# First layer of an eight-batch cross-attention kernel: the maxima's transfers moved ahead in SyncE's order, their semaphore split in two, the exponential's scores one step later, and three quarters of the constants moved behind the first loads

## The chip, the cores and the metric

One core of one Trainium2 chip. The metric is the device time of one execution in microseconds; less is better. Three runs of the kernel before gave 1808.19, 1814.33 and 1818.41 us.

## The reference, cut to what matters

Two layers run one after the other on x and ctx, eight batches each. The change is in the first, which works on x and ctx as (8, 256, 512), with 16 heads of 16 rows each:

```
q = Wq x + bq;  k = Wk ctx + bk;  v = Wv ctx + bv          # 1x1 convolutions over 256 channels
attn = softmax(where(mask, (q * 16**-0.5) . k, -inf))       # per head, 512 x 512
mean = attn . v;   ex2 = attn . (v * v)
std  = sqrt(relu(ex2 - mean * mean))
out  = (instance_norm(x) * std + mean) * mask
```

The second layer is a self-attention, a cross-attention and an MLP with layer norms. Its code is not touched; its first steps run beside the end of the first layer.

## The kernel before, in words

**Groups, windows, steps.** The 16 heads of 8 batches make 32 groups of four heads (`GROUPS`, n = 0 to 31; four groups to a batch). Every engine runs a loop over windows w, of eight steps s each. Step N = 8w + s of TensorE makes the *scores* of one head pair and one block of 128 queries (`scores`, L501). VectorE reduces them to negative row maxima (`maxima`, L598). After a window, VectorE spreads the eight maxima of each block (`spread_maxima`), TensorE turns them (item "turn", L492, step 1 of the next window), ScalarE copies them out of PSUM (`take_turn`, L798), and SyncE copies them with four transfers into two rows of q's rows in the ring (`tops_in`, L366, 4 KB each). Only then can TensorE make the *turned* product (`turned(M)`, L510, keys on the partitions), which contains the maxima as a row times a constant row, so that ScalarE can take the exponential straight out of PSUM (`exponentials`, L770). TensorE then multiplies the probabilities by v, v*v and ones (`weighted`, L524). M = N - LAG with `LAG = 12`: the turned products of group n start in window n + 1, step 4. The wait for the maxima stands in front of the first of them, for all four transfers (L554).

**The ring.** `ring` holds q and k rows of four groups (`RING = 4`), split in high and low parts. ScalarE and VectorE make the parts (L791, L591), SyncE writes them to DRAM (`rows_out`, L332, three transfers) and loads them laid out for the products (`rows_in`, L357, and `first_rows_in`, L348, for group 0). The scores of window w wait for both loads of group w (`landed`). The rows also have 16 constant ones for each slot and half: `constants_out` (L304) writes them to DRAM, from `scrap` for q, once, and from `far` for k, once for each batch, as two transfers of 256 KB that cover all four slots. `constants_written` waits for them.

**SyncE's order** is written out by hand and each of its instructions waits in turn. In a window w (n = w - 2): at w%4==2 `shares_in` (the load of z, L400); `regroup(2n)`, six transfers of the results of two heads (L295, L298), after their eviction by ScalarE (`take_values`, L804, at step 0); `tops_in(w - 1)`; at w%4==2 `shares_out` (L404, L409) and `far_out` (L304); in odd w `rows_out("k")`, and the loads of q and k rows of group w + 1; at w%4==3 two loads of the inputs; `regroup(2n + 1)` after the second eviction at step 4; in odd w the loads of group w + 2; in even w `rows_out("q")`. VectorE inverts z at step 3 of w%4==2 (L655).

**Before the loop** SyncE issues the inputs, both kinds of constants, the rows of slot 0, their loads, `ident` (L382), `w0` for v and `bv0`, the rows of slot 1 and their loads. VectorE waits for `ident` and makes `ident_r` (L685) before its first maximum. TensorE fills time in window 0 with matmuls whose result is not read (`busy`, L531). Item "v" 0 (L487) comes at step 4 of window 0.

Of the kernel before, what the change touches and what calls it, by code (L numbers as in the profile page):

```python
# [7 lines left out]
F32 = mybir.dt.float32  # L8
# [10 lines left out]
D = 512  # L19
# [3 lines left out]
HG = 4  # L23
NG = NH // HG
QD = P // HG
HD0 = S // NH
# [8 lines left out]
DMA = 16  # L35
# [4 lines left out]
ROWS = 64  # L40
CONST = 32
# [43 lines left out]
def layer0(nc, d, g):  # L85

    GROUPS = NB * NG
    PAIRS = GROUPS // 2
    LAG = 12
    RING, PROBS, OUTS = 4, 4, 3  # L90
    FINISH = 5
    X, ident, row, moments, ps = g["X"], g["ident"], g["row"], g["moments"], g["ps"]
# [26 lines left out]
    with ExitStack() as ctx:  # L119
# [3 lines left out]
        def sem(name):  # L123
            return g["whole"].enter_context(nc.semaphore("l0_" + name))
# [56 lines left out]
        s_first_out = {name: sem("first_out_" + name) for name in "qk"}  # L181
        s_first_in = [sem(f"first_in{p}") for p in range(2)]
        s_out = {name: sem("rows_" + name) for name in "qk"}
        s_top = sem("top")
        s_ring = {name: [sem(f"ring_{name}{k}") for k in range(RING)] for name in "qk"}
        s_score = sem("score")
        s_max = sem("max")
# [92 lines left out]
    def sync(eng, lead):  # L280
# [17 lines left out]
                    eng.dma_start(dst[b % 2][at:at + HD0, G // 2, :], v_out[base + HD0 * j:base + HD0 * (j + 1), n % OUTS, :])\  # L298
                       .then_inc(s_re[n % OUTS], DMA)

        def constants_out(k, src, done):

            for i in range(2):
                eng.dma_start(d["rows0"][k].rearrange("s p (i r) t -> i r (s p) t", i=2)[i, CONST:CONST + HD0],  # L304
                              src[ROWS * i + CONST:ROWS * i + CONST + HD0, None, :].broadcast_to([HD0, 2 * RING, D]))\
                   .then_inc(done, DMA)

        def far_out(b):

            eng.wait_ge(s_far, b + 1)  # L310
            if b:
                for n in range(max(NG * (b - 1), 1), NG * b):
                    eng.wait_ge(s_ring["k"][n % RING], loads_of(n) * DMA)
                if b == 1:
                    for p in range(2):
                        eng.wait_ge(s_first_in[p], 2 * DMA)
            constants_out(1, far, s_far_out)

        def rows_out(name, m, slots=(0, 1)):

# [15 lines left out]
        def constants_written(name, n):  # L336

            if name == "q":
                eng.wait_ge(s_const, 2 * DMA)
            else:  # L340
                eng.wait_ge(s_far_out, 2 * DMA * (n // NG + 1))

        def first_rows_in(name, p):

# [16 lines left out]
        def tops_in(n):  # L361

            taken(eng, "turn", n)
            for h in range(HG):
                at = ROWS * (h % 2) + CONST + 1
                eng.dma_start(q_rows[at:at + 2, n % RING, h // 2, :].bitcast(F32),  # L366
                              top[2 * h:2 * h + 2, n % 2, :].bitcast(F32)).then_inc(s_top, DMA)

        bits = d["mask0"].rearrange("b o t -> o b t").broadcast_to([P, NB, D])
        eng.dma_start(c_in[:, 0, :, :], d["ctx"][0].rearrange("(h p) t -> p h t", p=P)).then_inc(s_first_c, DMA)  # L370
# [1 line left out]
        eng.dma_start(X[:, 0, :, :], d["x"][0].rearrange("(h p) t -> p h t", p=P)).then_inc(s_first_x, DMA)  # L372
        eng.dma_start(w0[:, :, 0:S], d["w0"][:, :, 0:S]).then_inc(s_wq, DMA)
        eng.wait_ge(s_one, 1)
        constants_out(0, scrap, s_const)
        far_out(0)
        rows_out("k", 0, (0,))
        rows_out("q", 0, (0,))
        for p in range(2):
            first_rows_in("k", p)  # L380
            first_rows_in("q", p)
        eng.dma_start(ident[:], d["ident"]).then_inc(s_ident, DMA)  # L382
        eng.dma_start(w0[:, :, 2 * S:], d["w0"][:, :, 2 * S:]).then_inc(s_wv, DMA)
        eng.dma_start(bv0[:], d["bv0"]).then_inc(s_wv, DMA)
        rows_out("k", 0, (1,))
        rows_out("q", 0, (1,))
        rows_in("k", 1)
        rows_in("q", 1)
        eng.dma_start(m_in[:, 1:, :], bits[:, 1:, :]).then_inc(s_bits, DMA)
# [21 lines left out]

        for w in range(GROUPS + 3):
            n, b, ahead = w - 2, w // NG - 1, w // 2 + 1
            if w % NG == 2 and b >= 0:
                shares_in(b)
            if 0 <= n < GROUPS:
                regroup(2 * n)
            if 0 <= w - 1 < GROUPS:
                tops_in(w - 1)
            lead(w, False)  # L420
            if w % NG == 2 and b >= 0:
                shares_out(b)
            if w % NG == 2 and b + 2 < NB:
                far_out(b + 2)
            if w % 2 and ahead < PAIRS:
                rows_out("k", ahead)
                rows_in("q", 2 * ahead)
                rows_in("k", 2 * ahead)
            if w % NG == 3 and b + 3 < NB:
                made(eng, "v", 2 * (b + 1) + 1)  # L430
                load(b + 3)
            if 0 <= n < GROUPS:
                regroup(2 * n + 1)
            if w % 2 and ahead < PAIRS:
                rows_in("q", 2 * ahead + 1)
                rows_in("k", 2 * ahead + 1)
            if w % 2 == 0 and ahead < PAIRS:
                rows_out("q", ahead)
            if w == GROUPS - 2:
                made(eng, "k", PAIRS - 1)  # L440
                for k in range(3):
                    eng.dma_start(g["w_raw"][:, :, D * k:D * (k + 1)], d["w_self"][:, :, D * k:D * (k + 1)])\
                       .then_inc(s_wself[k], DMA)
            lead(w, True)

    def tensor(eng, lead):
# [91 lines left out]
        for w in range(GROUPS + 2):  # L538
            for s in range(8):
                N = 8 * w + s  # L540
                M = N - LAG
                if w < GROUPS:
                    if w == 0 and s in (0, 4):
                        eng.wait_ge(s_first_in[s // 4], 2 * DMA)
                    if w and s == 0:
                        landed(eng, w)
                    if N >= 2:
                        eng.wait_ge(s_max, N - 1)
                    scores(N)
                if N < LAG:  # L550
                    busy((0, 0, 3, 2, 0, 8, 0, 7, 0, 0, 1, 1)[N], VB, k_rows[:, 0, 0, :])
                if 0 <= M < 8 * GROUPS:
                    if M % 8 == 0:
                        eng.wait_ge(s_top, HG * DMA * (M // 8 + 1))  # L554
                    if M:
                        eng.wait_ge(s_exp, M)
                    turned(M)
                if 0 <= M - 1 < 8 * GROUPS:
                    weighted(M - 1)
                lead(w, s, False)  # L560
                for x in items_at(w, s):
                    item(*x)
                lead(w, s, True)

    def vector(eng, lead):
# [66 lines left out]

        def squares_of_x(b, h):
            if b == 0 and h == 0:
                eng.wait_ge(s_const, 2 * DMA)
            eng.tensor_tensor_reduce(scrap[:], X[:, b, h, :], X[:, b, h, :], 1.0, 0.0,
                                     ALU.mult, ALU.add, sums[:, b, 1, h:h + 1]).then_inc(links.sem, 1)
            eng.wait_ge(links.sem, links.after())
# [126 lines left out]
    def scalar(eng, lead):  # L765
# [7 lines left out]
        def masks(b):  # L773

            eng.wait_ge(s_bits if b else s_first_bits, DMA)
            if b >= 3:
                eng.wait_ge(s_masked, SB * (b - 2))
            eng.activation(mask[b % 3][:], m_in[:, b, :], ACT.Copy).then_inc(s_mask, 1)
            if b:
                eng.wait_ge(s_far_out, 2 * DMA * b)  # L780
            eng.wait_ge(s_mask, b + 1)
            eng.activation(far[:], mask[b % 3][:], ACT.Identity, bias=row[:, FAR_OFF:FAR_OFF + 1],
                           scale=row[:, FAR_AT:FAR_AT + 1]).then_inc(s_far, 1)
# [10 lines left out]
        def take_turn(n):  # L794
            made(eng, "turn", n)
            if n >= 2:
                eng.wait_ge(s_top, HG * DMA * (n - 1))
            eng.activation(top[0:2 * HG, n % 2, :], ps[0:2 * HG, MB, :], ACT.Copy).then_inc(s_free, 1)  # L798

        def take_values(n):  # L800
# [42 lines left out]
        for w in range(GROUPS + 2):  # L843
            b = w // NG
            for s in range(8):
                M = 8 * w + s - LAG
                if w % 2 == 0 and s in (4, 7) and w // 2 + 1 < PAIRS:
                    high_of("q" if s == 4 else "k", w // 2 + 1)
                if 0 <= M < 8 * GROUPS:
                    exponentials(M)  # L850
                if s == 6 and w % NG == 1 and b + 1 < NB:
                    masks(b + 1)
                if s in (0, 4) and 0 <= w - 2 < GROUPS:
                    take_values(2 * (w - 2) + s // 4)
                if s == turn_step(w) and 0 <= w - 1 < GROUPS:
                    take_turn(w - 1)
                if w == 1 and s in (0, 1):
                    high_weights(s)
                if w % NG == 1 and b + 1 < NB:
                    if s == 2:  # L860
                        high_x(b + 1)
                    if s == 4:
                        high_context(b + 1)
                if s == 3 and w % NG == 3 and 0 <= b - 1 < LAST - 1:
                    mean_squared(b - 1)
                if s == 6 and w % NG == 3 and 0 <= b - 1 < LAST - 1:
                    roots(b - 1)
                if (w, s) == (GROUPS - 1, 1):
                    mean_squared(LAST - 1)
                if (w, s) == (GROUPS, 0):  # L870
                    roots(LAST - 1)
                lead(w, s)
# [1433 lines left out]
```

## Time and profile before

| | before |
|---|---|
| three runs, median (lowest to highest) | 1814.33 us (1808.19 to 1818.41) |
| profiled execution: time / span | 1805.06 us / 1803.3 us |
| mean granted TensorE clock | 0.974 |
| busy: TensorE / VectorE / ScalarE / GpSimd | 1657.7 / 1279.9 / 1065.6 / 342.6 us |
| first scores, last scores (L501) | 26.5 us, 664.9 us |
| last weighted product (L524) | 710 us |

Times in rows are microseconds from the start of the span. "q" behind an engine's name marks its instruction queue: SPq rows are the issues of transfers, with the time that issuing took. "[1.24 <-DMA ring<-top]" says how long the engine was idle before the row and what ended that; "issue" is written where the profile finds no instruction that did. The granted clock is a share of 2.4 GHz. In a row of several instructions (x2) the second number is from the start of the first to the end of the last.

### The profile page before, as it was taken

How to read it: one execution, taken by the hardware profiler on the slowest of the kernel's cores; microseconds unless marked ns; L12 is line 12 of the kernel's file. 1: busy time of each engine (PE TensorE's matmuls, PEld its weight loads, DVE VectorE, ACT ScalarE, POOL GpSimd, SP SyncE). 2: the span in 40 equal slices, each digit the busy share in tenths (PEclk: the TensorE clock that was granted, in tenths of full speed). 3: DMA queues.
4: the chain of work that ended last, by engine and by line, in shares of the span. 5: the costliest groups of instructions: out<-in, count | busy, mean ns of one | idle time of the engine just before them, and what ended most of it. 6: DMA issues, size and time to landing. Idle time of an engine off the chain costs nothing.

```text
span 1803.3 us, 30832 instructions
## 1 busy us (share of the span) xinstructions
PE 1657.7 (92%) x10589; PEld 1124.1 (62%) x10589; DVE 1279.9 (71%) x2758; ACT 1065.6 (59%) x2351; POOL 342.6 (19%) x435
## 2 busy tenths in 40 slices
PE   6988888898888888899999989999999899999999
PEld 3333333333333334788878877888888788888888
DVE  2766867777777765798999889999999763232322
ACT  1556666666665565777877878888878752121111
POOL 0001111302111123232232222233322130000000
PEclk8999999999999999899999999999999899999999
DMA  5444453444444332233223434333333340000000
GB/s 181 138 137 136 143 153 96 144 119 137 122 125 140 112 123 69 84 74 81 69 68 102 113 87 124 89 89 89 92 93 83 88 129 13 1 24 1 24 17 19
DMA packets 108891, 167.97 MB, mean 93 GB/s; under 512 B 23616, under 2 KB 39360, under 8 KB 108608
## 3 DMA queue, kind: packets, MB, share of 16 engines
q1 hardware_dynamic: 96720, 140.74, 27.4%
q0 software_dynamic: 9472, 20.99, 4.6%
q10 hardware_dynamic: 2544, 4.26, 0.8%
q8 instruction: 86, 1.41, 0.3%
q14 instruction: 69, 0.57, 0.1%
HBM read 72.06 MB, written 34.60 MB: 59 GB/s over the span
## 4 chain that ended last, share of the span: by engine, by line
PE 53%; DVE 21%; SPq 8%; issue 7%; ACT 6%; DMA 4%; POOL 0%; ACTq 0%; DVEq 0%; POOLq 0%
PE ps L524 9%; PE ps L1928 9%; PE ps L1902 7%; PE ps L1251 4%; DVE at_t L1380 4%; DVE at_t L1385 4%; PE ps L1261 4%; PE ps L501 4%; SPq L298 3%; PE ps L510 3%; PE ps L1200 2%; PE ps L1907 2%; PE ps L478 2%; DMA ring<-top 2%; SPq L366 2%
## 5 line engine op out<-in xcount | busy, mean ns | idle before, releaser
L598 DVE TENSOR_REDUCE nmax<-ps 128x2 f32<-128x1024 f32 x256 | 310.9, 1222 | 159.6 <-PE ps L501 158.2
L770 ACT ACTIVATE prob<-ps 128x1024 f32<-128x1024 f32 x256 | 262.0, 1024 | 203.6 <-PE ps L510 198.7
L1588 ACT ACTIVATE at_prob<-at_t,at_nmax 128x256 f32<-128x256 f32 x512 | 256.5, 505 | 83.6 <-DVE at_nmax L1385 71.4
L524 PE MATMUL ps<-prob,v 128*64 128x512 f32 x1024 | 289.6, 644 | 4.0
L1385 DVE CUSTOM_DVE_ANT_0 at_t<-at_t,at_off 128x256 f32<-128x256 f32 x512 | 232.3, 490 | 8.8
L2087 DVE CAST mlp_h_hi<-mlp_h 128x512 fp32r<-128x512 f32 x64 | 28.4, 444 | 213.0 <-ACT mlp_h L1999 180.0
L1746 POOL TENSOR_TENSOR at_low<-at_low,at_high 128x512 fp32r<-128x512 f32 x64 | 87.2, 1362 | 471.6 <-DVE at_high L1414 471.6
L501 PEld LDWEIGHTS ps<-ring 64*128 64x128 f32 x512 | 49.6, 190 | 190.9 <-issue 149.4
L501 PE MATMUL ps<-ring 64*128 64x512 f32 x512 | 132.1, 513 | 35.2 <-issue 21.1
L1999 ACT ACTIVATE mlp_h<-ps,b 128x512 f32<-128x512 f32 x48 | 33.1, 690 | 218.3 <-PE ps L1902 218.3
L1200 PE MATMUL ps<-ident,at_prob 128*128 128x128 f32 x1024 | 157.3, 276 | 0.0
L510 PE MATMUL ps<-ring 64*128 64x512 f32 x512 | 109.6, 422 | 41.2 <-DMA ring<-top 38.3
L1189 PE MATMUL ps<-at_k_stack,at_q_stack 96*128 96x256 f32 x512 | 118.3, 314 | 27.4 <-ACT at_prob L1588 25.4
L1380 DVE SCALAR_TENSOR_TENSOR at_t<-ps,mask_self 128x512 f32<-128x512 f32 x192 | 131.2, 683 | 15.8 <-PE ps L1189 15.4
L1200 PEld LDWEIGHTS ps<-ident,at_prob 128*128 128x128 f32 x1024 | 121.6, 142 | 0.2 <-issue 0.2
L1703 ACT ACTIVATE at_probT<-ps 128x512 f32<-128x512 f32 x192 | 112.3, 585 | 11.5 <-PE ps L1200 11.3
L1189 PEld LDWEIGHTS ps<-at_k_stack,at_q_stack 96*128 96x128 f32 x512 | 82.3, 193 | 57.0 <-ACT at_prob L1588 47.7
L524 PEld LDWEIGHTS ps<-prob,v 128*64 128x64 f32 x1024 | 53.5, 139 | 94.1 <-issue 93.6
L1251 PE MATMUL ps<-at_x_hi,w_lo 128*128 128x256 f32 x352 | 99.4, 282 | 0.0
L1588 ACT ACTIVATION_READ_ACCUMULATOR at_prob<-at_t,at_nmax 128x1 f32 x512 | 98.6, 193 | 0.0
L888 POOL TENSOR_TENSOR v<-v 128x512 f32<-128x512 f32 x16 | 16.6, 1040 | 364.3 <-DVE v L619 364.3
L510 PEld LDWEIGHTS ps<-ring 64*128 64x128 f32 x512 | 50.5, 193 | 54.8 <-DMA ring<-top 44.6
(215 smaller groups left out, 3850.4 us busy)
## 6 DMA issues: line engine op xcount, KB each, us to landing
ring<-rows SPq DMA_DIRECT2D x62, 512.0 KB, 4.8
rows<-shares_of SPq DMA_DIRECT2D x90, 256.0 KB
at_k_stack<-at_high SPq DMA_DIRECT2D x256, 64.0 KB, 2.5
at_q_stack<-at_high SPq DMA_DIRECT2D x128, 64.0 KB, 2.7
at_q_stack<-at_high POOLq DMA_DIRECT2D x128, 64.0 KB, 2.5
at_q_stack<-at_low SPq DMA_DIRECT2D x128, 64.0 KB, 2.1
at_k_stack<-at_low POOLq DMA_DIRECT2D x128, 64.0 KB, 2.3
c_in<-in_ctx SPq DMA_DIRECT2D x8, 512.0 KB, 4.6
```

Source lines behind the costliest of these rows:

```text
L501: mm = eng.matmul(ps[:, SC + 2 * (N % 2) + i, :], q_rows[r, n % RING, p, P * j:P * (j + 1)], k_rows[r, n % RING, p, :], start=True, stop=True)
L510: mm = eng.matmul(ps[:, ST + i, :], k_rows[r, n % RING, p, P * c:P * (c + 1)], q_rows[r, n % RING, p, :], start=True, stop=True)
L524: mm = eng.matmul(ps[2 * QD * k:2 * QD * (k + 1), VB, :], v[:, c, HG * G + 2 * p + k, :], prob[:, M % PROBS, k, :], start=(c == 0), stop=( ...
L598: eng.tensor_reduce(nmax[:, n % 2, j, 2 * p:2 * p + 2], ps[:, at:at + 2, :], AX, ALU.max, negate=True).then_inc(s_max, 1)
L770: eng.activation(prob[:, M % PROBS, :, :], ps[:, ST:ST + 2, :], ACT.Exp, scale=float(HD0) ** -0.5).then_inc(s_exp, 1)
L1189: mm = eng.matmul(ps[:, SC + p, S * i:S * (i + 1)], q[:, P * j:P * (j + 1)], k, start=True, stop=True)
L1200: mm = eng.transpose(ps[:, PT + m % 2, P * k:P * (k + 1)], prob[:, m % 2, i, P * c:P * (c + 1)], ident[:])
L1251: mm = eng.matmul(out, w[a][:, c, col], src[z_][:, c, :], start=(c == 0 and k == 0), stop=(c == DC - 1 and k == 2))
L1380: eng.scalar_tensor_tensor(out=t[:, i, :, :], in0=ps[:, SC + i, :].rearrange("p (h k) -> p h k", h=2), scalar=-SCALE, in1=masks[mask_of(ru ...
L1385: ins = eng.tensor_tensor_reduce(t[:, i, k, :], t[:, i, k, :], off[:, j, :], 1.0, NEVER, ALU.add, ALU.min, nmax[:, m % 4, k:k + 1])
L1588: ins = eng.activation(prob[:, m % 2, i, :], t[:, p, i, :], ACT.Exp, scale=-1.0, bias=nmax[:, m % 4, i:i + 1], accum_out=z[:, T % 2, j, 2 ...
L1928: mm = eng.matmul(ps[:, YB + SB * j + s, :], x[:, n % RING, i, P * s:P * (s + 1)], w2(w, share), start=(fresh and k == 0), stop=(final and ...
```

## The change

Seven edits, all in `layer0`: `LAG` is 13; `tops_in` comes first in SyncE's window; `s_top` is two semaphores, one for each half of a group (two transfers), and TensorE waits for one of them ahead of each half's first turned product, ScalarE for both; the filling matmuls still end at step 12; evictions of results move from steps 0 and 4 to 1 and 5 (ahead of `take_turn` in step 1); `constants_out` takes a range of slots, and writes slot 0 (64 KB in each transfer) ahead of the first rows, and slots 1 to 3 (192 KB in each) behind the first loads; and `ident` moves behind these, behind the rows of slot 1 and behind v's weights and bias.

```diff
-    LAG = 12
+    LAG = 13
...
-        s_top = sem("top")
+        s_top = [sem(f"top{p}") for p in range(2)]
...
-        def constants_out(k, src, done):
+        def constants_out(k, src, done, first, last):
...
-                eng.dma_start(d["rows0"][k].rearrange("s p (i r) t -> i r (s p) t", i=2)[i, CONST:CONST + HD0],
-                              src[ROWS * i + CONST:ROWS * i + CONST + HD0, None, :].broadcast_to([HD0, 2 * RING, D]))\
-                   .then_inc(done, DMA)
+                eng.dma_start(d["rows0"][k, first:last].rearrange("s p (i r) t -> i r (s p) t", i=2)[i, CONST:CONST + HD0],
+                              src[ROWS * i + CONST:ROWS * i + CONST + HD0, None, :]
+                              .broadcast_to([HD0, 2 * (last - first), D])).then_inc(done, DMA)
...
-            constants_out(1, far, s_far_out)
+            constants_out(1, far, s_far_out, 0, RING if b else 1)
...
-                              top[2 * h:2 * h + 2, n % 2, :].bitcast(F32)).then_inc(s_top, DMA)
+                              top[2 * h:2 * h + 2, n % 2, :].bitcast(F32)).then_inc(s_top[h // 2], DMA)
...
-        constants_out(0, scrap, s_const)
+        constants_out(0, scrap, s_const, 0, 1)
         far_out(0)
         rows_out("k", 0, (0,))
         rows_out("q", 0, (0,))
         for p in range(2):
             first_rows_in("k", p)
             first_rows_in("q", p)
-        eng.dma_start(ident[:], d["ident"]).then_inc(s_ident, DMA)
+        constants_out(0, scrap, s_const, 1, RING)
+        constants_out(1, far, s_far_out, 1, RING)
+        rows_out("k", 0, (1,))
+        rows_out("q", 0, (1,))
         eng.dma_start(w0[:, :, 2 * S:], d["w0"][:, :, 2 * S:]).then_inc(s_wv, DMA)
         eng.dma_start(bv0[:], d["bv0"]).then_inc(s_wv, DMA)
-        rows_out("k", 0, (1,))
-        rows_out("q", 0, (1,))
+        eng.dma_start(ident[:], d["ident"]).then_inc(s_ident, DMA)
         rows_in("k", 1)
         rows_in("q", 1)
...
         for w in range(GROUPS + 3):
             n, b, ahead = w - 2, w // NG - 1, w // 2 + 1
+            if 0 <= w - 1 < GROUPS:
+                tops_in(w - 1)
             if w % NG == 2 and b >= 0:
                 shares_in(b)
             if 0 <= n < GROUPS:
                 regroup(2 * n)
-            if 0 <= w - 1 < GROUPS:
-                tops_in(w - 1)
             lead(w, False)
...
-                if N < LAG:
+                if N < 12:
                     busy((0, 0, 3, 2, 0, 8, 0, 7, 0, 0, 1, 1)[N], VB, k_rows[:, 0, 0, :])
                 if 0 <= M < 8 * GROUPS:
-                    if M % 8 == 0:
-                        eng.wait_ge(s_top, HG * DMA * (M // 8 + 1))
+                    if M % 4 == 0:
+                        eng.wait_ge(s_top[M % 8 // 4], 2 * DMA * (M // 8 + 1))
...
-                eng.wait_ge(s_top, HG * DMA * (n - 1))
+                for p in range(2):
+                    eng.wait_ge(s_top[p], 2 * DMA * (n - 1))
...
-                if s in (0, 4) and 0 <= w - 2 < GROUPS:
+                if s in (1, 5) and 0 <= w - 2 < GROUPS:
                     take_values(2 * (w - 2) + s // 4)
```

The counts that other instructions wait for on the constants' semaphores (`constants_written`, `squares_of_x`, `masks`) are raised to fit the constants' two parts.

## Rows read from the trace of the kernel before

**Rows 1.** Waits, longest first, from 50 to 700 us: total, times, longest.
```profile
PE ps L510 <- DMA ring<-top: 38.3, 20, 3.9
...
PE ps L501 <- issue: 21.1, 14, 2.4
```

**Rows 2.** Timeline of window 5 (start, length, engine, line, instruction).
```profile
123.55 0.22 SPq L295 DMA_DIRECT2D sums<-v_out  x1
...
125.33 0.59 ACT L798 ACTIVATE top<-ps 8x512 fp32r<-8x512 f32 x1 [0.73 <-PE ps L492]
...
126.70 2.46 SPq L366 DMA_DIRECT2D ring<-top  x4
...
129.33 2.00 SPq L332 DMA_DIRECT2D rows<-shares_of  x3
...
130.31 0.49 PE L510 MATMUL ps<-ring 64*128 64x512 f32 x2 [1.24 <-DMA ring<-top]
...
131.50 6.37 SPq L357 DMA_DIRECT2D ring<-rows  x2
...
141.34 0.50 PE L501 MATMUL ps<-ring 64*128 64x512 f32 x2 [1.81 <-issue]
```

**Rows 3.** Line L357, the load of k rows issued within 137 to 138.
```profile
L357 SPq DMA_DIRECT2D ring<-rows x1: 387/387/387, 137.5 to 137.5; - x1
...
DMA to landing us min/median/max: 3.8/3.8/3.8
```

**Rows 4.** Timeline of windows 14 and 15, SyncE and the copies of the maxima.
```profile
308.49 0.59 ACT L798 ACTIVATE top<-ps 8x512 fp32r<-8x512 f32 x1 [0.72 <-PE ps L492]
...
313.20 0.35 SPq L404 DMA_DIRECT2D shares<-z  x1
...
326.35 0.59 ACT L798 ACTIVATE top<-ps 8x512 fp32r<-8x512 f32 x1 [0.73 <-PE ps L492]
...
329.98 2.81 SPq L366 DMA_DIRECT2D ring<-top  x4
...
332.95 2.03 SPq L332 DMA_DIRECT2D rows<-shares_of  x3
```

**Rows 5.** z: its inversion in window 14; its load's landing at 305 and at 719.
```profile
312.63 0.54 DVE L655 RECIPROCAL z<-z 128x64 f32<-128x64 f32 x1
...
DMA to landing us min/median/max: 4.4/4.4/4.4
...
DMA to landing us min/median/max: 2.0/2.0/2.0
```

**Rows 6.** Stretches: length, busy PE, PEld, DVE, ACT, POOL, granted clock, DMA share, GB/s.
```profile
172.00:174.00 2.00, 2.00 (x8) 0.50 (x4) 0.00 (x0) 1.11 (x2) 0.00 (x0) 0.50 0.48 155
221.70:240.96 19.26, 19.18 (x81) 6.82 (x81) 11.27 (x11) 11.17 (x13) 1.99 (x3) 0.91 0.47 126
304.30:322.16 17.86, 17.69 (x81) 6.61 (x81) 11.65 (x11) 11.17 (x13) 2.35 (x3) 1.00 0.51 136
```

**Rows 7.** Timeline of the first 40 us.
```profile
19.75 5.16 SPq L348 DMA_DIRECT2D ring<-rows  x4
...
26.47 1.22 PE L501 MATMUL ps<-ring 64*128 64x512 f32 x4 [9.65 <-DMA ring<-rows]
...
28.47 0.23 DVE L685 CAST ident_r<-ident 128x128 fp32r<-128x128 f32 x1 [16.08 <-DMA ident<-in_ident]
...
35.09 1.02 PE L467 MATMUL ps<-X,w 128*128 128x512 f32 x2
...
37.88 0.69 ACT L791 ACTIVATE shares_of<-ps,b 128x512 fp32r<-128x512 f32 x1 [26.27 <-DMA rows<-shares_of]
...
39.41 2.05 PE L487 MATMUL ps<-w,c_in 128*128 128x128 f32 x16 [2.87 <-DVE shares_of L591]
```

**Rows 8.** The stretch in which the first rows go to DRAM (columns as in rows 6).
```profile
15.90:23.60 7.70, 0.92 (x5) 0.42 (x3) 0.00 (x0) 0.00 (x0) 0.00 (x0) 0.81 0.33 124
```

**Rows 9.** Timeline of window 31, the first turned product.
```profile
657.34 0.50 PE L510 MATMUL ps<-ring 64*128 64x512 f32 x2 [3.04 <-DMA ring<-top]
```

More of the change, by code:

```diff
@@ L338, in constants_written @@
             if name == "q":
-                eng.wait_ge(s_const, 2 * DMA)
+                eng.wait_ge(s_const, 2 * DMA * (2 if n else 1))
             else:
-                eng.wait_ge(s_far_out, 2 * DMA * (n // NG + 1))
+                eng.wait_ge(s_far_out, 2 * DMA * (n // NG + (2 if n else 1)))
         def first_rows_in(name, p):
@@ L634, in squares_of_x @@
             if b == 0 and h == 0:
-                eng.wait_ge(s_const, 2 * DMA)
+                eng.wait_ge(s_const, 4 * DMA)
             eng.tensor_tensor_reduce(scrap[:], X[:, b, h, :], X[:, b, h, :], 1.0, 0.0,
@@ L779, in masks @@
             if b:
-                eng.wait_ge(s_far_out, 2 * DMA * b)
+                eng.wait_ge(s_far_out, 2 * DMA * (b + 1))
             eng.wait_ge(s_mask, b + 1)
```

## The prediction

> **What bounds the kernel now.** I read the list of waits of the first layer first, then the timeline of single windows, and last the first 42 us. The change touches only the first layer (to about 720 us); the later layers are taken as they are. In the list, TensorE's matmuls stand still in two places that concern the change [rows 1]: before a turned product of L510, for transfers of the maxima (38.3 us in 20 stalls), and before the scores of L501, put down to "issue" (21.1 us in 14). Fourteen is the number of even windows from 4 to 30, and a wait that no engine ends is one for a transfer. Which of the two sets the length of an odd window is the whole question.
>
> The timeline of window 5 answers it [rows 2]. SyncE issues six transfers of results (regroup, from 123.55), then the four of the maxima (126.70), though the maxima were ready at 125.92 (L798, 125.33 and 0.59), then the k rows to DRAM (L332, 129.33), then the loads of q and k rows (L357). The k load goes out at 137.5 and takes 3.8 us to land [rows 3]: 141.3, and TensorE's scores of window 6 start at 141.34 after 1.81 us of idleness. The 1.24 us that TensorE lost to the maxima at 130.31 lie inside this wait: the rows would not have come sooner without it. So an odd window is a chain of SyncE: maxima ready, ten transfers issued, k rows out, k rows in, scores. In even windows no rows are needed at the end and TensorE's own work sets the pace.
>
> **The order of SyncE, windows with w%4==1 (and 3).** Before, regroup is issued while the turn is still being made, and the maxima follow 0.78 us after they are ready. After, SyncE waits for the maxima with nothing issued: they go from 125.92, 2.46 us, to 128.4; the six of regroup take 3.1 us (123.55 to 126.7) and end at 131.5; the k rows start at 131.7 instead of 129.33 [rows 2]. That is +2.35 us, and the rest of the chain (12.0 us from 129.33 to 141.34) is the same. Eight windows have this form (3, 5, 9, 13, 17, 21, 25, 29): **+18.8 us**. Window 1 has no regroup and keeps its length. Bounds: 1.6 us each (if regroup's issues overlap the landing of something I count twice) to 2.9 (if the regroup packets just ahead slow the k rows).
>
> **The six windows 7 to 27 with w%4==3.** Here SyncE is behind: in window 14 the shares go out at 313.20, and from there it is hardly ever free until the maxima of window 15 at 329.98, though these were ready at 326.94 [rows 4]. What starts that run moves: the load of z now stands behind the maxima. They are ready at 309.08 (L798, 308.49 and 0.59), are out by 311.6, z is issued by 312.0, regroup by 315.1. z lands 2.0 us after its issue on a quiet queue, so at 314, and VectorE, which took it at 312.63, stands 1.3 us, which its slack in even windows hides [rows 5]. The shares go out after regroup at 315.2: 2.0 us later than at 313.20, and everything in SyncE's order behind them with it. So SyncE comes to the maxima of window 15 at about the time at which they are ready (326.94), regroup follows them, and the k rows start at about 335.0 instead of 332.95 [rows 4]: +2.05 us each, **+12.3 us**. If z needed 4.4 us, it would be 1.7 us more each, +10 in all; if the queue had drained meanwhile, nothing. I take the middle since the queue was quiet there.
>
> **Two semaphores and step 13.** They free TensorE from most of its 38.3 us. In the 14 windows above this pays nothing: TensorE only comes earlier to the scores that wait for rows. It pays where no rows follow, in window 31 (3.04 us [rows 9]) and, with under 1 us, in window 32: **-3.5 us**, between 0 and -4. One more wait per group on TensorE and two instead of one on ScalarE cost no row that I can find, under 0.1 us each. The step more at the end (turned and weighted products of one step, under 2 us) lies in windows where the next layer's matmuls fill TensorE; I take 0. The results of a half are evicted one step later (s 1 and 5); in s 1 this copy now comes just ahead of the maxima's on ScalarE, in the 0.72 us that it stood idle there [rows 4], so 0 to 0.1 us.
>
> **TensorE's clock.** The idleness in odd windows, till now split between two places, comes together in front of the even window's scores: 1.24 + 1.81 + 2.35, some 5.4 us. Right behind the stall for the maxima in window 7 the granted clock was 0.50, the 1.2 GHz level [rows 6]. An even window that had such a stretch (window 10) took 19.26 us, at 0.91; window 14, at 1.00, took 17.86 [rows 6]. I charge 1.4 us to the four that end on w%4==2 and ran at full clock (6, 14, 26, 30): **+5.6 us**; three (10, 18, 22) had it already, and in those with w%4==0 VectorE's extra work covers it, I take 0 (if not, up to 1.4 each, +9.8). The Trainium skill, "TensorE: Matmul & The Clock Gate", section on HAM oscillation, describes a kernel in which each wait for a transfer sends the clock back to half; by that all eleven even windows still at full clock would pay, 15 us in place of 5.6.
>
> **The head.** The constants ahead shrink from 1.05 MB to 0.26. At 124 GB/s [rows 8] 0.79 MB are 6.3 us, not all of which the rows behind them win, since TensorE, ScalarE and VectorE have to make the rows meanwhile; I let the first scores start 4 us earlier than 26.47 [rows 7], between 2 and 6. But VectorE makes no maximum before the identity has landed: ident_r at 28.47, 16.08 us idle before it [rows 7], and ident now stands behind the other 0.79 MB of constants and six transfers of 128 KB. These too are writes to DRAM, in both cases 0.79 MB: 6.3 us for each of the two. Start of that: the last ring load, issued at 24.9 before (19.75 and 5.16 [rows 7]), now 20.9, lands some 3.2 later; 24.1 + 6.3 + 6.3, and 1.2, an estimate, for the 0.45 MB of wv, bv and ident: 37.9. ident_r is then made at 37.9 instead of 28.47. From there to q item 1 (L467, 35.09 and 1.02) is 7.64 us, then copy and rest, 1.5: item v at 47.1 instead of 39.41 [rows 7]: **+8 us** (before, the copy also stood until 37.88 for the rows of slot 1; that wait is now covered). Bounds: +2 (ident lands soon after issue: 12 issues of 0.6 us behind 20.9, 3.5 to land, 31.6, while the wait of 37.88 stays) and +10. The Trainium skill, "DMA: Bandwidth & Descriptors", section Bandwidth, gives a fit of 2.0 us plus bytes by 436 GB/s; by it the two blocks of writes would take 3.6 us and the head would lose about 2. The row of 124 GB/s decides here.
>
> **Sum.** 18.8 + 12.3 - 3.5 + 5.6 + 8 = +41 us on the profiled execution's 1805.06: 1846. Its time lies 9.3 us under the median of the runs (1814.33); on that scale 1855.
>
> **Rivals.** (a) *The head costs little*: ident is not held up by the writes. For it: its packets are few. Against: it needed 3.5 us with only loads ahead of it (issued after 24.9, made at 28.47), and writes are slower. Time 1855 - 6 = 1849; still slower. (b) *Everything at its upper bound*: z late (+10), half clock in all even windows (+10), regroup packets ahead of the k rows (+7): 1880. For it: z took 4.4 us to land in window 14 [rows 5]. (c) *Faster*: the wait for the maxima at L510 paces odd windows. Its place is TensorE's order, its price 32 us (38.3 less windows 1, 31 and 32 and small change), gained: 1855 - 31 - 5.6 - 32 = 1786. It decides if the k rows have slack of more than 3.6 us (2.35 of delay and 1.24 of stall) before the scores. Against it: 3.8 us after 137.5 is the very start of the scores [rows 2, 3], and the 14 idle stretches at L501. (d) *No difference*: the rows' trip to DRAM, not its start, is pinned (the q load beside it takes most of the 6.0 us from 131.50), so a later start is caught up, and ident comes early: windows +0.3 each, head +2, end -3.5: 1817. Against it: SyncE issued the k load only when the k rows had landed, and that wait began with the k rows' own issue at 129.33 [rows 2].
>
> **Chances.** Forecast 0.70, (a) 0.10, (b) 0.06, (c) 0.07, (d) 0.07. A measurement of this kernel tells some 0.5% (9 us) from no change. All of the forecast, (a) and (b) are slower by more than that: 0.86; (d) 0.07 the same; (c) 0.07 faster. The range takes the forecast, (a) and (b) with their bounds: low end, order 25, clock 0, head +2, end -4, against the profiled execution's scale, 1828; high end 1882.
>
> **What would show it.** Right: in odd windows SyncE's maxima directly when ready, then six of regroup, k rows 2.3 us later against them; odd windows longer by 2.35 us where w%4==1; the stalls at L510 mostly gone, and those "issue" stalls before the scores of even windows near 5 us, 65 us and more in sum; ident_r near 38 us; clock at 0.5 after these stalls. Wrong: the k load landing well ahead of the scores, ident_r before 32, or the first layer ending earlier than now.

## The result, and the profile after

| | before | after |
|---|---|---|
| median (lowest to highest) | 1814.62 us (1808.19 to 1818.41) | 1870.32 us (1867.23 to 1870.47) |
| ratio, 95% interval | | 1.031 (1.028 to 1.034) |
| profiled execution: span | 1803.3 us | 1865.4 us |
| mean granted TensorE clock | 0.974 | 0.954 |
| busy: TensorE / VectorE / ScalarE | 1657.7 / 1279.9 / 1065.6 us | 1669.1 / 1276.1 / 1064.0 us |

The change costs 56 us by the medians and 62.1 by the two profiled spans. The forecast was 1855 us in a range of 1828 to 1882. One of the four executions of an experiment below (the k rows first, with the change around it) took 1851.79 us at a granted clock of 0.833, where the others had 0.967 to 0.969, and is left out of its time.

Where the 62.1 us went can be read off the starts of each window's first scores (L501, now L503). The length of a window is the difference of two such starts. The sums, in us (the last column is the prediction's term):

| stretch | before | after | difference | foretold |
|---|---|---|---|---|
| to the scores of window 1 (head) | 48.6 | 59.2 | +10.6 | +8 |
| window 1 | 16.6 | 16.6 | 0.0 | 0 |
| windows 3 and w%4==1 from 5 (8) | 163.4 | 183.6 | +20.2 | +18.8 |
| w%4==3, 7 to 27 (6) | 136.1 | 145.5 | +9.4 | +12.3 |
| w%4==2, 2 to 30 (8) | 145.0 | 153.5 | +8.5 | +5.6 |
| w%4==0, 4 to 28 (7) | 135.9 | 150.4 | +14.5 | 0 |
| window 31 to the end of the span | 1157.6 | 1156.5 | -1.1 | -3.5 |

The waits of the changed kernel, 50 to 760 us (total, times, longest), which answer to [rows 1]:

```profile
PE ps L503 <- issue: 55.5, 10, 7.0
...
PE ps L503 <- DMA ring<-rows: 32.5, 5, 6.7
...
PE ps L512 <- DMA ring<-top: 5.2, 5, 1.5
```

The stalls for the maxima are down from 38.3 to 5.2 us, as the edit meant them to be. TensorE now spends the time in front of the even windows' scores: 88 us where it was 21.1 (five of the stretches are now put down to the rows' load by name; window 2 is among the 15, with 0.95 us). Window 5 of the changed kernel, the timeline beside [rows 2]:

```profile
139.75 0.59 ACT L801 ACTIVATE top<-ps 8x512 fp32r<-8x512 f32 x1
...
140.36 2.50 SPq L366 DMA_DIRECT2D ring<-top  x4
142.90 0.41 SPq L295 DMA_DIRECT2D sums<-v_out  x1
...
146.34 2.03 SPq L332 DMA_DIRECT2D rows<-shares_of  x3
148.53 6.68 SPq L357 DMA_DIRECT2D ring<-rows  x2
...
158.77 0.80 PE L503 MATMUL ps<-ring 64*128 64x512 f32 x2 [6.67 <-issue]
```

The maxima leave 0.02 us after they are ready (140.34), but the k rows start 6.0 us after that moment, where it was 3.4 (129.33 less 125.92). The scores follow 12.4 us behind the start of the k rows, where it was 12.0, and now at 0.80 us a pair instead of 0.50. The second of the two loads, that of the k rows, is issued at 154.83 (line L357, issued within 154.5 to 155.3, beside [rows 3]):

```profile
L357 SPq DMA_DIRECT2D ring<-rows x1: 382/382/382, 154.8 to 154.8; - x1
...
DMA to landing us min/median/max: 3.8/3.8/3.8
```

It lands at about 158.6, and the scores start at 158.77. This holds for every even window from 4 to 30, in the kernel before and in the changed one: the last load of rows lands 0.09 us before the scores start, 14 times out of 14 in each trace.

Stretches of the changed kernel (columns as in [rows 6]):

```profile
60.00:640.00 580.00, 481.54 (x2152) 186.25 (x2152) 397.11 (x508) 322.54 (x369) 85.86 (x69) 0.91 0.41 120
...
158.77:162.50 3.73, 3.73 (x12) 1.29 (x12) 1.23 (x1) 1.02 (x1) 0.00 (x0) 0.50 0.70 226
```

Window 6 starts at a granted clock of 0.50, the 1.2 GHz level. So do 13 of the 14 even windows from 4 to 30, all behind 4.6 to 7.0 us of idleness; window 28, behind 3.47 us, starts at 1.00 and loses clock later. Over the whole window it is 0.85 to 0.92 in all 14, where before it was 1.00 in eleven and 0.91 in three (10, 18, 22). Last, the head (timeline, beside [rows 7]):

```profile
26.26 6.79 SPq L332 DMA_DIRECT2D rows<-shares_of  x6
...
36.65 0.43 SPq L388 DMA_DIRECT2D ident<-in_ident  x1
...
40.37 0.23 DVE L687 CAST ident_r<-ident 128x128 fp32r<-128x128 f32 x1 [27.89 <-DMA ident<-in_ident]
```

The first scores come at 23.8 instead of 26.5, and then VectorE stands until 40.4 for the identity; item v comes at 50.05. The identity lands 3.7 us after its issue, about as fast as before; it is late because SyncE comes to issue it only at 36.65, after 6.8 us for the six transfers of rows and 3.5 for v's weights and bias.

### The profile page after: what moved, and what is told of

Read it like the earlier page. It is cut to its first block, busy times and chain, and to the rows that moved or that the text cites. A ratio compares the mean times of both kernels' runs of the same rounds, so it can differ in the third digit from the quotient of the medians.

```text
span 1865.4 us, 30868 instructions
## 1 busy us (share of the span) xinstructions
PE 1669.1 (89%) x10589; PEld 1126.5 (60%) x10589; DVE 1276.1 (68%) x2758; ACT 1064.0 (57%) x2351; POOL 342.7 (18%) x435
## 4 chain that ended last, share of the span: by engine, by line
PE 44%; DVE 20%; SPq 13%; DMA 10%; issue 7%; ACT 5%; POOL 1%; ACTq 0%; DVEq 0%; POOLq 0%
PE ps L1931 9%; PE ps L1905 7%; PE ps L526 6%; DMA ring<-rows 5%; DVE at_t L1383 4%; PE ps L1254 4%; DVE at_t L1388 4%; SPq L298 4%; SPq L366 3%; PE ps L1264 3%; PE ps L503 3%; SPq L332 2%; DMA rows<-shares_of 2%; PE ps L1203 2%; PE ps L1910 2%
## 5 line engine op out<-in xcount | busy, mean ns | idle before, releaser
L526 PE MATMUL ps<-prob,v 128*64 128x512 f32 x1024 | 299.3, 665 | 0.9
L503 PE MATMUL ps<-ring 64*128 64x512 f32 x512 | 137.3, 533 | 117.7 <-issue 55.5
L503 PEld LDWEIGHTS ps<-ring 64*128 64x128 f32 x512 | 51.3, 196 | 275.2 <-issue 196.2
L2002 ACT ACTIVATE mlp_h<-ps,b 128x512 f32<-128x512 f32 x48 | 33.1, 690 | 218.4 <-PE ps L1905 218.4
L1383 DVE SCALAR_TENSOR_TENSOR at_t<-ps,mask_self 128x512 f32<-128x512 f32 x192 | 131.2, 683 | 21.3 <-PE ps L1192 20.9
L512 PE MATMUL ps<-ring 64*128 64x512 f32 x512 | 114.3, 438 | 7.9 <-DMA ring<-top 5.2
L1216 PE MATMUL ps<-at_probT,at_v 128*32 128x128 f32 x2048 | 83.8, 282 | 0.4 <-ACT at_probT L1706 0.4
L1931 PE MATMUL ps<-mlp_w_hi,mlp_h_hi 128*128 128x512 f32 x256 | 80.1, 394 | 2.4 <-POOL mlp_w_lo L2054 1.0
```

The lines of the kernel that those rows point to most:

```text
L503: mm = eng.matmul(ps[:, SC + 2 * (N % 2) + i, :], q_rows[r, n % RING, p, P * j:P * (j + 1)], k_rows[r, n % RING, p, :], start=True, stop=True)
L526: mm = eng.matmul(ps[2 * QD * k:2 * QD * (k + 1), VB, :], v[:, c, HG * G + 2 * p + k, :], prob[:, M % PROBS, k, :], start=(c == 0), stop=( ...
L1383: eng.scalar_tensor_tensor(out=t[:, i, :, :], in0=ps[:, SC + i, :].rearrange("p (h k) -> p h k", h=2), scalar=-SCALE, in1=masks[mask_of(ru ...
L1931: mm = eng.matmul(ps[:, YB + SB * j + s, :], x[:, n % RING, i, P * s:P * (s + 1)], w2(w, share), start=(fresh and k == 0), stop=(final and ...
```

## The experiments

All ratios are against the kernel before, on the same chip; "before" is 1814 to 1817 us in each. Not all experiments ran on one chip, so a difference between two changed kernels carries these 2 us or so of doubt. Each window length is from one profile. The first four take the change apart.

**The head alone.** The kernel before with the head's part of the diff.

> The kernel before, with the head of the change alone (slot 0's constants first, the rest and the identity behind). Theory (the head's loss is the identity landing late, and it is separate from the windows): item v of window 0 at about 50 us instead of 39.4, all later windows as before, 10 to 11 us slower than before. Rival (part of the 62 us in the head is caused by the other edits): under 5 us slower.

Measured: 1824.24 us, ratio 1.0064 (1.0045 to 1.0083), +10 us. ident_r was made at 41.21, item v came at 51.89, near the 50 expected. The theory holds by the medians of the runs. The one profile shows more, +17.6 us of span: the scores of window 1 start 14.1 us later than before (62.71), windows 1 to 30 are 6.7 longer, and the rest is 3.1 shorter. In the head, item v ran at half speed here (3.68 us, against 2.05 in the changed kernel); the later windows were not touched, and I leave their 6.7 us as scatter.

**The order alone.** The kernel before with this:

```diff
+            if 0 <= w - 1 < GROUPS:
+                tops_in(w - 1)
             if w % NG == 2 and b >= 0:
                 shares_in(b)
             if 0 <= n < GROUPS:
                 regroup(2 * n)
-            if 0 <= w - 1 < GROUPS:
-                tops_in(w - 1)
```

> The kernel before, with the maxima's transfers first in SyncE's window and nothing else (12 steps, one semaphore, old head). Theory (the k rows' chain sets odd windows): k rows start 2.3 us later against the maxima, odd windows 1 to 3 us longer, even windows 1.5 to 2.5 us longer by the clock, together 40 to 53 us slower, though the stalls at L510 in windows with w%4==3 go. Rival (the step of 13 and the late evictions do the harm): within 10 us of before.

Measured: 1860.18 us, 1.0247 (1.0217 to 1.0278), +46. The k rows of window 5 start 6.0 us after the maxima are ready (135.79 less 129.77), the windows of the third line of the table last 184.7, those with w%4==3 145.6, the even ones 299.5 in all where they had 280.9. The loss is as expected. One part of the expectation failed: in five of the six windows 7 to 27 with w%4==3 the stall for the maxima did not go, it fell from 3.5 to 3.9 us to 2.7 to 2.9.

**The later step and the two semaphores, in the old order.**

```diff
-    LAG = 12
+    LAG = 13
...
-                if s in (0, 4) and 0 <= w - 2 < GROUPS:
+                if s in (1, 5) and 0 <= w - 2 < GROUPS:
```

> The kernel before, with 13 steps, evictions at steps 1 and 5 and two semaphores, but SyncE's old order and the old head. Theory: regroup now waits for an eviction that ends only when the maxima are ready too, so its 3.1 us lie between these and the k rows just as in the changed kernel, whatever the order: 20 to 45 us slower. Rival (only the order harms, the later step alone frees TensorE from its stalls for the maxima): 0 to 15 us faster than before.

Measured: 1856.64 us, 1.0226 (1.0192 to 1.0261), +42. So two edits cost 42 and 46 us by themselves, and both together with the head no more than 56: they are one loss, reached in two ways. The timeline of window 5 in this run shows it:

```profile
132.45 0.60 ACT L805 ACTIVATE v_out<-ps 128x512 f32<-128x512 f32 x1
...
133.04 0.59 ACT L799 ACTIVATE top<-ps 8x512 fp32r<-8x512 f32 x1
133.07 0.22 SPq L295 DMA_DIRECT2D sums<-v_out  x1
...
136.23 2.46 SPq L366 DMA_DIRECT2D ring<-top  x4
...
138.86 2.01 SPq L332 DMA_DIRECT2D rows<-shares_of  x3
```

The eviction that regroup waits for ends at 133.05, half a microsecond before the maxima are ready (133.63). Regroup used to be issued while the maxima were being made; now nearly all of its issues and those of the maxima stand behind that moment in either order, and the k rows start 5.2 us after it. (The edit moves steps, evictions and semaphores together; that the eviction does the harm is read from the timeline, no run moves it alone.)

**The identity back.** The changed kernel with `ident` ahead of the second part of the constants.

```diff
+        eng.dma_start(ident[:], d["ident"]).then_inc(s_ident, DMA)
         constants_out(0, scrap, s_const, 1, RING)
...
-        eng.dma_start(ident[:], d["ident"]).then_inc(s_ident, DMA)
```

> The changed kernel, with the identity's load back right behind the first loads of rows, ahead of the rest of the constants. Theory (identity): ident_r near 28 us or a little earlier, item v near 40, 9 to 11 us faster than the changed kernel. Rival (the rows of slot 1, behind the constants, hold item v as well): item v not before 45, under 5 us faster than the changed kernel.

Measured: 1863.68 us, 6.6 less than the changed kernel, between the two expectations. ident_r is made at 26.01, and item v comes at 40.73, as the theory had it. But it is held there by the other wait, the copy of q item 1 until the rows of slot 1 are out (39.20), and TensorE, idle for 6.5 us, then takes it at a granted clock of 0.50 (timeline):

```profile
39.20 0.69 ACT L793 ACTIVATE shares_of<-ps,b 128x512 fp32r<-128x512 f32 x1 [27.28 <-DMA rows<-shares_of]
...
40.73 3.79 PE L489 MATMUL ps<-w,c_in 128*128 128x128 f32 x16 [6.46 <-DVE shares_of L593]
```

**The clock.** The changed kernel, where TensorE fills its wait for the rows in even windows with matmuls that nobody reads.

```diff
-                    if w and s == 0:
-                        landed(eng, w)
                     if N >= 2:
                         eng.wait_ge(s_max, N - 1)
+                    if w >= 4 and w % 2 == 0 and s == 0:
+                        busy(22, SC, k_rows[:, (w - 1) % RING, 0, :])
+                    if w and s == 0:
+                        landed(eng, w)
```

> The changed kernel, with 22 matmuls whose result nobody reads ahead of TensorE's wait for the rows, in even windows from 4 on (they write the banks that the window's first scores overwrite). Theory (even windows are longer because TensorE starts them at half clock after an idle stretch of 6 us): granted clock about 1.0 in the first layer, even windows back to 17.9 and 19.6 us, 15 to 25 us faster than the changed kernel. Rival (they are longer because SyncE's work is late in them too): granted clock up, time within 5 us of the changed kernel.

Measured: 1850.72 us, 1.021 (1.0153 to 1.0268), 20 us less than the changed kernel. Windows with w%4==2 last 137.6 us together instead of 153.5, those with w%4==0 140.8 instead of 150.4; the odd ones are not shorter (6.2 us longer where w%4==3, which is why 25.5 us in the even windows give 20 in time). The granted clock, same columns and stretch as above:

```profile
60.00:640.00 580.00, 541.19 (x2504) 240.59 (x2502) 406.18 (x525) 332.35 (x381) 86.94 (x70) 0.97 0.42 124
```

Nothing of SyncE's order was touched here, so the even windows' 23 us are in the main the clock's. It did not come back everywhere: windows 8, 16, 20 and 24 still last 21.0 to 21.1 us at a granted 0.92, the other three of their kind 17.6 to 19.5 at 1.00.

**The k rows first.** The kernel before, with only this moved:

```diff
+            if w % 2 and ahead < PAIRS:
+                rows_out("k", ahead)
             if w % NG == 2 and b >= 0:
                 shares_in(b)
...
             if w % 2 and ahead < PAIRS:
-                rows_out("k", ahead)
                 rows_in("q", 2 * ahead)
```

> The kernel before, with the k rows' three transfers first in SyncE's odd windows (their data are ready then), the rest in the old order. Theory (the k rows' chain sets odd windows): the k load lands well ahead of the scores, their idle stretches at L501 go, odd windows with w%4==1 about 1.8 us shorter, those with w%4==3 unchanged or up to 1 us longer, since the maxima go 2 us later there: 8 to 20 us faster than before. Rival (the load's landing and the scores coincide without one setting the other): within 5 us.

Measured: 1849.49 us, 1.0194 (1.016 to 1.0229), **35 us slower**: a miss of sign. The idle stretches before the scores did go, but the stalls for the maxima, which had cost almost nothing, took over (waits of this run):

```profile
PE ps L511 <- DMA ring<-top: 81.8, 19, 7.9
```

Window 17 of this run (timeline) tells why they are longer than SyncE's two microseconds:

```profile
388.52 1.96 SPq L332 DMA_DIRECT2D rows<-shares_of  x3
...
391.90 0.59 ACT L799 ACTIVATE top<-ps 8x512 fp32r<-8x512 f32 x1 [0.73 <-PE ps L493]
391.93 2.22 SPq L298 DMA_DIRECT2D second<-v_out  x1
...
395.85 2.46 SPq L366 DMA_DIRECT2D ring<-top  x4
...
399.48 0.80 PE L511 MATMUL ps<-ring 64*128 64x512 f32 x2 [3.84 <-DMA ring<-top]
```

A transfer of 32 KB behind 0.4 MB of k rows takes 2.22 us to issue instead of 0.59. The maxima leave 3.4 us after they are ready (392.49), where it was 0.8 before, with the turned product only three steps behind, and the stall is 3.84 us instead of 1.26. In windows 7 to 23 with w%4==3 the maxima leave 6.7 to 7.5 us late and the stalls are 7.2 to 7.9 us.

**The k rows first, with the change around it.** The changed kernel with the identity early and the k rows ahead of the maxima.

> The changed kernel with the identity early and the k rows' three transfers first in SyncE's odd windows, ahead of the maxima. Theory: now nothing that TensorE waits for stands behind regroup but the loads of rows; odd windows about 17.2 us (w%4==1) and 19 to 20 (w%4==3), no stall over 1 us at L510, clock at 1.0: 35 to 55 us faster than before, the fastest of all. Rival (chains of transfers only take turns: the loads of rows, still behind regroup, set the same time): not faster than before by over 10 us.

Measured: 1791.45 us, 0.9879 (0.9834 to 0.9925), 23 us faster than before, short of the 35 expected. The seven windows with w%4==1 from 5 last 121.8 us instead of 143.2, 17.4 each, as expected; those with w%4==3 last 140.1, near 23.3 instead of the 19 to 20 expected, with stalls for the maxima of 1.5 to 5.2 us, since there SyncE comes late and the k rows go ahead of the maxima.

**The k rows between.** The changed kernel, maxima first, k rows next, regroup last.

```diff
             if 0 <= w - 1 < GROUPS:
                 tops_in(w - 1)
+            if w % 2 and ahead < PAIRS:
+                rows_out("k", ahead)
...
             if w % 2 and ahead < PAIRS:
-                rows_out("k", ahead)
                 rows_in("q", 2 * ahead)
```

> The changed kernel, with the k rows' three transfers between the maxima and regroup in odd windows instead of behind regroup. Theory (k rows' chain; its length counts, not that the maxima are first): k rows start 3.1 us earlier against the maxima, odd windows with w%4==1 near 20 us instead of 23, with w%4==3 1.5 to 3 us shorter; even windows as in the changed kernel where the idle stretch is still over 3 us: 35 to 45 us faster than the changed kernel, so 10 to 20 slower than before. Rival (odd windows are set by the loads' own duration or by the write's, whatever its start): within 10 us of the changed kernel.

Measured: 1829.36 us, 1.0059 (1.003 to 1.0088), as expected: 41 us less than the changed kernel, by the place of three transfers (36 by the two profiled spans). The windows with w%4==1 from 5 last 144.4 us together instead of 160.9 (20.6 each), those with w%4==3 129.7 instead of 145.5.

**Both places.** The old head, 13 steps and two semaphores; in w%4==1 the k rows first; in w%4==3 the maxima, the k rows, the load of q rows, then regroup.

> Head of the kernel before; 13 steps and two semaphores; k rows first in windows with w%4==1, and in those with w%4==3 the maxima first, then k rows and the load of q rows, then regroup. Theory (in the run with k rows first everywhere, the maxima waited in the transfer queue behind 0.4 MB of k rows where SyncE was late): stalls at L510 under 1.5 us in w%4==3, these windows near 20 us instead of 23.3, the head 5 us shorter than in that run: 1765 to 1780 us in all. Rival (the stall in w%4==3 comes from SyncE being late with the rest, whatever is first): over 1785.

Measured: 1781.61 us, 0.9816 (0.9794 to 0.9839), just above the range expected. The stalls for the maxima are 1.0 us at most in windows 7 to 27 with w%4==3, as the theory had it. The two kinds of odd windows last 120.1 and 126.1 us (21.0 each instead of near 20 for the second kind); the w%4==0 windows behind the latter 150.4, as in the changed kernel, TensorE idle for 3.0 to 3.9 us in front of them (w 4 to 28), with a granted clock of 0.85 to 0.92 over each.

**And the clock.** The same with 12 unread matmuls in front of the w%4==0 windows.

> The run with the mixed order, with 12 unread matmuls ahead of TensorE's wait for the rows in the seven windows w%4==0, where that run still stood idle for 3.0 to 3.9 us. Theory (the clock after an idle stretch of 3 us and more costs the next window 1.5 to 2.5 us): those windows near 20 us instead of 21 to 22.5, 8 to 14 us faster than the mixed order. Rival (these windows are bound by VectorE, whatever the clock): under 4 us.

Measured: 1771.63 us, 0.975 (0.9719 to 0.9781), 10 us less than without. These windows last 139.2 us instead of 150.4, within the expectation; windows 12, 16 and 24 still last 21.0 us at a granted 0.92. This is the fastest kernel of the study, 2.5% faster than before.

**The head in another order.** The kernel before with slot 0's constants first, then the first loads, identity, v's weights and bias, rows of slot 1, and the other constants last.

> The kernel before, with slot 0's constants first, then the first loads, the identity, v's weights, the rows of slot 1, and the rest of the constants last. Theory (each thing of the head costs where something waits for it): first scores near 24, ident_r near 26, item v 36 to 37 instead of 39.4, window 1 at 46 to 48: 0 to 3 us faster than before. Rival: the rest of the constants, now ahead of the rows' loads of group 1, delays window 1 by over 2 us.

Measured in a single run: 1812.55 us beside 1814.93, no difference that one run can tell. Item v came at 36.51 and the scores of window 1 at 45.7 instead of 48.6, but window 1 gave 2.2 of this back to a stall of 4.05 us at L510. The expectation and the rival each hold in part.

## Why the prediction was right, point by point

The forecast of +41 us fell 15 us short by the medians, and 21 by the profiles (+62.1). By the table, 17.4 of these 21 are the clock's in even windows, 2.6 the head's, 2.4 the end's and 1.4 the w%4==1 windows', less 2.9 in the w%4==3 windows. So the path and its price were right, and the clock was the term that was mis-sized.

- **What sets an odd window** was read rightly. The strongest proof is the run with the k rows between: the maxima are as early as in the changed kernel, the turned products as late, and moving three transfers alone gives 41 us back. The share of +18.8 us was +20.2; in window 5 the k rows start 2.6 us later against the maxima, for 2.35 foretold.
- **w%4==3**: +9.4 us for +12.3. z landed 1.6 us after its issue at 346.80, VectorE stood 0.68 us for it in window 14 (6.6 us in seven such waits over the layer), and the maxima of window 15 left at 362.50, 0.7 us after they were ready. The k rows start 7.9 us after the maxima are ready (369.65 less 361.80), where it was 6.0. The mechanism was as said, a little cheaper.
- **The two edits are not a sum of parts.** The prediction charged the order alone with the loss and the later step with nothing but gains. The later step is enough to cause it: the eviction at step 1 ends when the maxima are ready. The step that failed is the sentence on evictions, which priced the copy on ScalarE at 0 to 0.1 us and did not ask who waits for it. It did not spoil the sum only because the order had already paid for the same delay, and that was luck.
- **The clock** was the mis-sized term: +5.6 us foretold, +23.0 measured; with the wait filled the even windows were 25.5 us shorter. Two errors. I let VectorE's extra work hide it in w%4==0; these windows were 2.1 us longer each, and of the 14.5 us the filled wait gave back 9.6. And I took an affected window at full loss to be no worse than window 10 (19.26 us); with 6.7 us of idleness ahead, windows 6 and 14 took 20.36 and 19.86. The idle stretches behind the w%4==1 windows were 6.2 to 6.9 us rather than my 5.4, probably since TensorE, no longer stalled on the way at half clock, came sooner; no run separates this. What the Trainium skill says of waits for transfers that send the clock back each time ("TensorE: Matmul & The Clock Gate", HAM oscillation) fits this case better than my reading of it: 13 of the 14 windows started at a granted 0.50, and all 14 had 0.85 to 0.92 over their length.
- **The head**: ident_r at 40.37 for 37.9, item v at 50.05 for 47.1; +10.6 us for +8. Most of the miss lies at the start: the last load of the first rows went out at 22.42, not 20.9, and the first scores came 2.65 us earlier, not 4. From there to ident_r it was 18.0 us for 17.0. The sum took the identity to land late behind the writes; the trace shows that it was issued late, since the issues of the rows ahead of it took 6.8 us for six and not 0.6 each, and the six transfers' stretch (26.2 to 33.1) moved 106 GB/s, not 124. The fit that gave 2 us stands in the Trainium skill ("DMA: Bandwidth & Descriptors") under "Anatomy of one DMA — SWDGE (gpsimd) path", not under Bandwidth, and is one for transfers that GpSimd issues. It does not carry over to these writes, which SyncE issues: the run with the head alone lost 10.
- **The end**: window 31's stall for the maxima fell from 3.04 to 0.08 us, but from its scores to the end only 1.1 us were gained. The last weighted product came 66.8 us after the scores of window 31 instead of 65.0, and what follows it was 2.9 us shorter. The step more, which I took at 0 here, probably ate up what the stall gave: this stretch is 66.4 to 68.3 us in all eight kernels with 13 steps, and 63.1 to 65.0 in four of the five with 12. No run changes the step alone.
- **The rivals.** (a), the head costs little, is refuted by the run with the head alone (+10), though the identity did not wait behind the writes but for its issue. (d), no difference, is refuted by the order alone (+46): a later start of the k rows is not caught up. (c), faster, is refuted with its own condition: no slack in the k rows, no gain. But the run with the k rows first showed that the wait at L510 stands close behind: once the rows are early, it is the one that decides. Rival (b) named the right thing, half clock in every even window, and was given 0.06; its other two terms came small or not at all (z landed in 1.6 us in window 14, and in window 5 the scores followed the k rows by 12.4 us for 12.0). Its sum is 1882, the range's end, not 1880.

## What to carry to other kernels

A stall that the profile names is worth nothing until you have looked at what the same engine waits for next: here most of 38 us of named stalls lay inside a wait that was put down to "issue", visible only as a load landing 0.09 us before the instruction that needs it. In a queue issued in order, whatever waits for a late event (the maxima) must not stand ahead of work that is ready and starts a long chain (rows out, rows in); and moving the event that something in the queue waits for is a reordering too. Where TensorE must wait for several microseconds, look at the granted clock behind the wait and put its price into the sum, or fill the wait: here the even windows from 4 to 28 that had run at full clock were 1.4 to 2.6 us longer behind 3.5 to 7.0 us of idleness.

## What was not expected of the hardware

A small transfer can be slow to issue behind large ones: 2.22 us for 32 KB behind 0.4 MB of rows to DRAM, where the median of its kind is 0.59 (in the run with the k rows between, 2.16 in window 5). And matmuls that nobody reads, in an idle stretch of 3 to 7 us, gave back 20 us in one kernel and 10 in another.
